# Mixer factors in PSUM and attention values that come out transposed

### Which function is being tuned?

```python
# 32 images, 64 tokens each, 1024 columns; attention has 32 heads of 32
A  = exp(A_abslog + 1j * A_phase);  dtA = log(A)                # (64, 64)
Cc = (x[..., 0] + 1j * x[..., 1]) * (A - 1) / dtA               # (32, 64, 64)
h  = 2 * real(einsum('chn,hnl->chl', Cc, exp(dtA[:, :, None] * arange(1024))))

q, k, v = heads(layernorm(h) @ wq.T, @ wk.T, @ wv.T);  rotate q, k
p = softmax(causal(q @ k.T / sqrt(32)))
h = h + (p @ v) @ wo.T

y = layernorm(h) @ dequant4(qweight, lut4).T + bias             # lut4 of 16 entries, bit planes
h = h + y
```

### What does the change do?

In the mixer's setup, the exponents' products move from GpSimd to VectorE. The `y` factors are written to four PSUM banks, and VectorE builds both power tables with one operand from there; GpSimd builds both halves of the coefficients instead of one half and `q2_pow`. In the attention, the probabilities are divided by their row sums before they are transposed (sum and reciprocal on VectorE, product on GpSimd). The value product now holds `v` as the weight and streams the probabilities, so that it puts out the transposed attention directly: the eight transposes of `o_n`, the `normalise` step and the column of ones in `v` go. `v` is written straight into its block layout by ScalarE and VectorE (two operations of 64 partitions where there was one of 128), and eight copies by DMA a turn go. The order of the turn on all engines is adapted, and the columns of `wo` are permuted on the host to match.

```diff
 # setup, VectorE (GpSimd's two products of the setup are removed)
+            V.tensor_tensor(powers, abslog.unsqueeze(2).broadcast_to(full), mults_s.unsqueeze(1).broadcast_to(full),
+                            ALU.mult).then_inc(S["logs_ready"], 1)
...
+            times_powers(COLS["x1"][0], L3, XC)
             dve.wait_ge(S["table_sin"], 13)
-            times_powers(COLS["y1"][0], L4, YC)
+            for name in ("y1", "y2"):
+                for half in range(2):
+                    hs = slice(half * T // 2, (half + 1) * T // 2)
+                    V.tensor_tensor(y_of(name, half), table[:, hs, col(name)], powers[:, hs, YC], ALU.mult).then_inc(S["table_ready"], 1)
 # mixer, VectorE
-                    V.tensor_tensor(w4, c_in[:, k, :, 0].unsqueeze(2).broadcast_to(sw), gp1[:, hs].unsqueeze(3).broadcast_to(sw),
-                                    ALU.mult).then_inc(S["w_mult"], 1)
-                    V.tensor_tensor(q1_pow[:, par].rearrange("p h (a b) -> p h a b", b=L4),
-                                    table[:, hs, col("x1")].unsqueeze(3).broadcast_to(sq),
-                                    table[:, hs, col("y1")].unsqueeze(2).broadcast_to(sq), ALU.mult).then_inc(S["q1_ready"], 1)
+                    for name, q, ready in (("1", q1_pow, "q1_ready"), ("2", q2_pow, "q2_ready")):
+                        V.tensor_tensor(q[:, par].rearrange("p h (a b) -> p h a b", b=L4),
+                                        table[:, hs, col("x" + name)].unsqueeze(3).broadcast_to(sq),
+                                        y_of("y" + name, half)[:, ys].unsqueeze(2).broadcast_to(sq), ALU.mult).then_inc(S[ready], 1)
 # mixer, GpSimd
-                    Gp.tensor_tensor(w_tmp[:, par]...c_in[:, k, :, 1]...gp2...).then_inc(S["wt_mult"], 1)
-                    Gp.tensor_tensor(q2_pow[:, par]...table x2...table y2...).then_inc(S["q2_ready"], 1)
+                    for part, gp, w, done in ((0, gp1, w_pow, "w_mult"), (1, gp2, w_tmp, "wt_mult")):
+                        Gp.tensor_tensor(w[:, par]...c_in[:, k, :, part]...gp...).then_inc(S[done], 1)
 # attention, TensorE
                 def prob_transposes(c):
-                    pe.wait_ge(S["s_exp"], 4 * t + c + 1)
+                    pe.wait_ge(S["s_normed"], 4 * t + c + 1)
...
                 def values_chunk(c):
-                                out_bank[r, 2 * j * VW:(2 * j + 2) * VW], p_t[:, c % 2, pp, j, r], v_bd[:, vp, i, :, pair]
+                        rows, at = slice(pair % 2 * T, pair % 2 * T + T), pair // 2 % 4 * P
+                        for i in range(IMGS):
+                            o = O_BANKS[c // 2][rows, at + i * T:at + i * T + T]
+                            for n, (pp, vp) in enumerate(((0, 0), (0, 1), (1, 0))):
+                                last = nc.tensor.matmul(o, v_bd[:, vp, i, pair], p_t[:, c % 2, pp, j, i * T:i * T + T],
+                                                        start=(n == 0), stop=(n == 2))
...
-                    transpose8(o_n, M[0], M[1], S["ot_pe"])
 # attention, VectorE: sum and reciprocal ahead of the transposes in place of normalise
+                def summed(c):
+                    dve.wait_ge(S["s_exp"], 4 * t + c + 1)
+                    V.reduce_sum(sums[:, c % 2], scores[:, c % 2], AX.X).then_inc(S["s_summed"], 1)
+                    dve.wait_ge(S["s_summed"], 4 * t + c + 1)
+                    V.reciprocal(inv[:, c % 2], sums[:, c % 2]).then_inc(S["inv_ready"], 1)
 # attention, GpSimd
+                def normed(c):
+                    pool.wait_ge(S["inv_ready"], 4 * t + c + 1)
+                    Gp.tensor_tensor(scores[:, c % 2], scores[:, c % 2], inv[:, c % 2].unsqueeze(2).broadcast_to([P, CH, T]),
+                                     ALU.mult).then_inc(S["s_normed"], 1)
 # v goes straight to its blocks (ScalarE the high part, VectorE the low part); stack_values is removed
+                for i in range(IMGS):
+                    last = nc.scalar.activation(v_block(0, i, half), v_image(bank, i), ACT.Copy, scale=XS / (XS * WS))
```

More of the change, by code:

```diff
@@ L150, in build @@
         scores = B(F32, 2, CH, T)
-        o_n = B(F32, L)
+        dq_term = B(F32, 2, HALF)
         o_t = B(F16, 2, KT, P)
@@ L173, in build @@
         mx = B(F32, 2, CH)
-        inv = B(F32, CH)
+        sums, inv = B(F32, 2, CH), B(F32, 2, CH)
         C = carver()
@@ L216, in wait_ahead, with y_of, v_block, v_image @@
             nc.vector.tensor_copy(carrier[0:1, 1:2], carrier[0:1, 0:1])
+        def y_of(name, half):
+            return banks[4 + 2 * (name == "y2") + half][:, :].rearrange("p (t n) -> p t n", n=L4)
+        def v_block(part, i, r):
+            return v_bd[r * T:r * T + T, part, i, :, r * HD:r * HD + HD]
+        def v_image(bank, i):
+            return bank[i * T:i * T + T, :].rearrange("p (h d) -> p h d", d=HD)
         def col(name):
@@ L306, in turn @@
                 sp.dma_start(h_res.rearrange("p (a l) -> p a l", a=L1), h0_rows[t]).then_inc(S["res_loaded"], 16)
-                if more:
-                    stack_values(t + 1)
-                else:
+                if not more:
                     prefetch_c()
@@ L467, in values_chunk @@
                     if c == 0:
-                        pe.wait_ge(S["v_stacked"], 16 * 8 * (t + 1))
-                    if c >= 1:
-                        pe.wait_ge(S["o_ready"], 4 * t + c)
+                        pe.wait_ge(S["dqt_lo"], t)
+                        pe.wait_ge(S["v_lo_ready"], 2 * t + 2)
+                    if c == 2 and qkv:
+                        pe.wait_ge(S["qt_lo"], 2 * u + 1)
                     for j in range(CH // 2):
                         pair = c * CH // 2 + j
[L473 to L477, removed]
+                        rows, at = slice(pair % 2 * T, pair % 2 * T + T), pair // 2 % 4 * P
[4 more added lines that the diff above has]
+                                                        start=(n == 0), stop=(n == 2))
                     last.then_inc(S["av_pe"], 1)
@@ L490, in body @@
                         pe.wait_ge(S["h1_ready"], 2 * t)
-                    product(G[1], x_t, Q, 1, S["q_pe"], FRONT)
+                    product(G[1], x_t, Q, 1, S["q_pe"])
                 if att and not qkv:
                     score_chunk(2)
+                    score_chunk(3)
                     prob_transposes(0)
-                    score_chunk(3)
+                    prob_transposes(1)
+                    values_chunk(0)
+                    prob_transposes(2)
+                    values_chunk(1)
+                    prob_transposes(3)
                 elif att:
@@ L500, in body @@
                 if qkv:
-                    product(G[1], x_t, Q, 1, S["q_pe"], BACK)
                     product(G[2], x_t, K, 0, S["k_pe"], FRONT)
-                if att:
-                    pe.wait_ge(S["dqt_lo"], t)
-                    values_chunk(0)
+                if att and qkv:
                     prob_transposes(1)
-                    if qkv:
-                        score_chunk(3)
+                    score_chunk(3)
                 if qkv:
                     product(G[2], x_t, K, 0, S["k_pe"], BACK)
+                    if att:
+                        values_chunk(0)
                     pe.wait_ge(S["q_rotated"], 4 * u + 4)
@@ L535, in body @@
                     transpose8(rot, M[2], M[3], S["kt_pe"])
-                    product(G[2], x_t, V, 1, S["v_pe"], FRONT)
+                    product(G[2], x_t, V, 1, S["v_pe"])
                 if att and not qkv:
@@ L689, in values_half @@
                 act.wait_ge(S["v_pe"], 2 * u + half + 1)
-                act.wait_ge(S["v_stacked"], 16 * 8 * u)
-                nc.scalar.activation(v_hi[:, 16 * half:16 * half + 16, 0:HD], bank[:, :].rearrange("p (h d) -> p h d", d=HD),
-                                     ACT.Copy, scale=XS / (XS * WS)).then_inc(S["v_hi_ready"], 1)
+                act.wait_ge(S["av_pe"], NCH * u)
+                if isinstance(u, int) and u == 0:
+                    act.wait_ge(S["zeros_ready"], 1)
+                for i in range(IMGS):
+                    last = nc.scalar.activation(v_block(0, i, half), v_image(bank, i), ACT.Copy, scale=XS / (XS * WS))
+                last.then_inc(S["v_hi_ready"], 1)
             def body(t, att, qkv, ln):
@@ L707, in p_hi, with o_hi @@
                                          ACT.Copy, scale=PS).then_inc(S["pt_hi"], 1)
+                def o_hi(half):
+                    if half == 0:
+                        act.wait_ge(S["wo_pe"], 2 * t)
+                    act.wait_ge(S["av_pe"], 4 * t + 2 * half + 2)
+                    nc.scalar.activation(o_t[:, 0, 4 * half:4 * half + 4].rearrange("p k t -> p (k t)"), O_BANKS[half][:, :], ACT.Copy,
+                                         scale=1.0 / PS).then_inc(S["ot_hi"], 1)
                 def dq_terms(v0, v1):
@@ L728, in body @@
                     exps(0)
+                    exps(1)
                     p_hi(0)
-                    exps(1)
-                    dq_terms(0, 2)
```

(97 more changed lines are left out.)

94 lines of the change are left out of this document (26 added, 68 removed).

### Where does the old version spend its time?

The page is one execution under the profiler, slowest core; times in us unless marked ns, Lnnn a source line. Parts: engine busy times, 40 slices in busy tenths (PEclk is TensorE's granted clock), DMA queues, the critical chain, the costliest instruction groups (busy, mean ns, idle before and its releaser), DMA issues.

```text
span 1212.5 us, 21773 instructions
## 1 busy us (share of the span) xinstructions
PE 1094.0 (90%) x7616; PEld 590.0 (49%) x7616; DVE 778.2 (64%) x1451; ACT 445.5 (37%) x729; POOL 467.6 (39%) x401
## 2 busy tenths in 40 slices
PE   0577397999999999999999999999999967999998
PEld 0465344545555455555545455454545534544554
DVE  8999576655748566574855657585574757655553
ACT  5233154525435253443625435362543522101100
POOL 2767201625436263453626435272543533000000
PEclk9988789999999999999999999999999977999999
DMA  2355365234251423424143252423424173221221
GB/s 93 123 185 191 124 179 137 41 93 84 61 120 26 106 48 84 94 60 109 31 101 61 74 112 42 106 36 96 78 62 106 27 201 122 79 103 71 104 104 52
DMA packets 171229, 112.95 MB, mean 93 GB/s; under 512 B 131008, under 2 KB 157760, under 8 KB 171200
## 3 DMA queue, kind: packets, MB, share of 16 engines
q1 hardware_dynamic: 171200, 112.58, 35.7%
HBM read 49.36 MB, written 29.10 MB: 65 GB/s over the span
## 4 chain that ended last, share of the span: by engine, by line
PE 46%; DVE 16%; SPq 12%; DMA 10%; issue 7%; POOL 3%; ACT 2%; DVEq 0%; ACTq 0%; POOLq 0%
PE bank L407 34%; SPq L280 10%; DMA s_work<-h_scratch 6%; DMA s_work<-in_qwords 4%; DVE s_work L1045 3%; PE bank L398 3%; POOL s_work L1253 3%; PE bank L461 2%; PE bank L476 2%; PE bank L385 2%; ACT s_work L717 2%; PE bank L386 2%; DVE s_work L926 2%; DVE s_weights L894 1%; DVE s_work L910 1%
## 5 line engine op out<-in xcount | busy, mean ns | idle before, releaser
L407 PE MATMUL bank<-s_weights,s_work 128*128 128x512 f16 x3840 | 867.2, 381 | 8.7 <-DVE s_work L926 5.3
L407 PEld LDWEIGHTS bank<-s_weights,s_work 128*128 128x128 f16 x3840 | 370.9, 98 | 430.2 <-DVE s_work L1065 8.7
L1253 POOL TENSOR_TENSOR s_work<-s_work 128x512 f32<-128x512 f32 x232 | 297.7, 1283 | 162.5 <-ACT s_work L717 146.5
L717 ACT ACTIVATE s_work<-s_work 128x512 f32<-128x512 uint16 x248 | 171.6, 717 | 69.1 <-DVE s_work L1045 37.2
L1257 POOL TENSOR_TENSOR s_work<-s_work 128x512 f32<-128x512 f32 x64 | 66.8, 1044 | 308.9 <-DVE s_work L989 308.9
L680 ACT ACTIVATE s_work<-bank 128x512 f16<-128x512 f32 x160 | 85.8, 586 | 175.0 <-PE bank L398 175.0
L926 DVE SCALAR_TENSOR_TENSOR s_work<-bank,s_work 128x512 f16<-128x512 f32 x160 | 102.7, 681 | 40.0 <-ACT s_work L680 39.8
L699 ACT ACTIVATE s_work<-s_work 128x512 f32<-128x512 f32 x64 | 40.1, 627 | 225.3 <-POOL s_work L1257 225.3
L1065 DVE SCALAR_TENSOR_TENSOR s_work<-bank,s_work 128x512 f32<-128x512 f32 x32 | 22.0, 686 | 129.3 <-DMA s_work<-h_scratch 127.5
L385 PE MATMUL bank<-s_work 128*128 128x256 f32 x128 | 47.8, 461 | 63.1 <-DVE s_work L917 61.7
L398 PE MATMUL bank<-s_ident,s_work 128*128 128x128 f32 x640 | 86.3, 280 | 14.1 <-DVE s_work L944 14.1
(11 more groups left out here) (90 smaller groups left out, 910.1 us busy)
## 6 DMA issues: line engine op xcount, KB each, us to landing
s_work<-h_scratch SPq DMA_DIRECT2D x48, 512.0 KB, 4.4
s_work<-s_work SPq DMA_DIRECT2D x384, 64.0 KB, 2.1
s_work<-in_w_t SPq DMA_DIRECT2D x32, 512.0 KB, 4.1
h_scratch<-s_work SPq DMA_DIRECT2D x32, 512.0 KB, 3.4
s_work<-s_work SPq DMA_DIRECT2D x128, 66.0 KB
out_h<-s_work SPq DMA_DIRECT2D x16, 512.0 KB, 2.9
wf_scratch<-s_work SPq DMA_DIRECT2D x15, 256.0 KB, 3.0
s_weights<-wf_scratch SPq DMA_DIRECT2D x4, 960.0 KB, 12.9
```

Source lines behind the costliest of these rows:

```text
L407: last = nc.tensor.matmul(bank[:, :], x[:, xp, k], w(k, wp, half), start=(k == 0 and n == 0), stop=(k == KT - 1 and n == 2))
L717: nc.scalar.activation(dq_term[:, v % 2] if v else dq_w, dq_mask[:, v % 4], ACT.Copy, scale=dq_lut[:, v:v + 1]).then_inc(S["dq_termed"], 1)
L1253: Gp.tensor_tensor(dq_w, dq_w, dq_term[:, v % 2], ALU.add).then_inc(S["dq_sum"], 1)
```

### How fast was the old version?

| what | value |
|---|---|
| time, median of three runs | 1215.8 us |
| profiled execution: its own time | 1214.23 us |
| profiled execution: span | 1212.5 us |
| TensorE matmul busy | 1094.0 us, 90% |
| TensorE weight loads busy (beside the matmuls) | 590.0 us, 49% |
| VectorE busy | 778.2 us, 64% |
| ScalarE busy | 445.5 us, 37% |
| GpSimd busy | 467.6 us, 39% |
| mean granted TensorE clock | 0.968 of full |

### Faster or slower?

Change in run time: +3.0%.

The changed kernel takes 1252.04 us (median of four runs, 1250.75 to 1253.05) against 1215.28 us before: the ratio is 1.0305, with a 95% interval of 1.0287 to 1.0324. It is slower by 37 us. The profiled execution took 1252.84 us, its span is 1251.1 us.

The account below looks back on a forecast made before the run. VectorE was taken to bound the mixer and TensorE the attention. From 1215.8 us, 21 (mixer) and 11 (attention: 17 for transposes, 6 given back) come off, giving about 1184 us, between 1160 and 1210.

Parts of the forecast that it names:

- Mixer: In the mixer, where VectorE is the limit: 1.3 us saved a chunk over 16 chunks, about 21 us.
- the addition and the split are shorter because GpSimd disturbs them less: In the mixer: GpSimd has less to do, shortening the two VectorE operations that stay by an estimated 0.6 us.
- TensorE, below full clock, would stop more gain: In the mixer: more than about 21 us isn't likely, since TensorE comes next, below full clock.
- the setup would break even: In the mixer's setup: VectorE takes over work but is disturbed less, so no net change.
- Attention, what leaves TensorE: In the attention, TensorE-bound: eight transposes a turn of 0.13 us go, over 16 turns 17 us.
- the new form of the value product: In the attention: it keeps its number of matmuls and nearly its columns, so no change was counted.
- Attention, what is added: In the attention: added VectorE, ScalarE and GpSimd work fits idle time; sum and product ahead of probability transposes cost 6 us.
- The way to a slower kernel that it named: In the attention: two transposes a turn each wait an extra 1.73 us, 52 us over 15 turns; 1230 us; slower: 0.13.

### Why was the prediction wrong?

It forecast 1184 us and a faster kernel; measured were 1252.0 us. The main cause of the outcome is that the division of the probabilities was moved into the first third of each turn, where VectorE was already as long as TensorE: with the sums, reciprocals and products left out, everything else of the change kept, the kernel takes 1152.3 us, so they cost about 100 us. Of these, 89 us are seen in the timeline of the changed kernel's 15 turns: 56 us in which TensorE waits for the first divided probabilities, and 34 us by which the matmuls right behind these waits are slower.

**Mixer: right in kind, too small.** The prediction gave it 21 us, by at most 1.37 us for a power table with one operand in PSUM. With the mixer's part of the change alone the kernel took 1178.5 us, 37 us less than before. The table takes 1.21 us, the addition of the coefficients 0.83 instead of 1.17 and the weight split 1.43 instead of 1.81; with two tables in place of operations of 2.03 and 1.39 us that is 6.4 - 4.7 = 1.7 us a chunk, 28 us over 16 chunks, where 1.3 us a chunk were predicted. That the addition and the split are shorter because GpSimd disturbs them less, as the prediction held, was not tried by itself; GpSimd was busy for 43 us over the chunks instead of 67. The prediction also held that TensorE, below full clock, would stop more gain, and that the setup would break even. In fact TensorE became busier in the stretch from 60 to 80 us (19.13 us instead of 16.20) at a granted clock of 0.94 instead of 0.85, its matmuls in the mixer went from 0.46 to 0.41 us, and the first of them starts at 32.8 instead of 37.3 us. From the first to the last of them it is 69.0 us instead of 97.9. These two are 33 of the 37 us; the rest was not traced.

**Attention, what leaves TensorE: the right kind, its size not shown alone.** The prediction took 17 us for the eight transposes. Against the kernel with the new mixer alone, the one without the division gained another 26 us; that also contains the old normalisation, which it leaves out, and waits such as the 3.2 us in 320 that the kernel before had. The prediction put the new form of the value product at nothing: a group of its 24 matmuls takes 0.58 us to the next start where it took 0.50, four times a turn, so about 5 us over the kernel go the other way.

**Attention, what is added: this step failed.** The prediction said that the added work of VectorE, ScalarE and GpSimd "fits into their idle time", without looking where in a turn that idle time lies, and gave back 6 us. VectorE is busy for 206 of 320 us, but its idle time lies elsewhere in the turn. Before the change it had, from the first to the last mask of the scores (the step that adds the causal mask), 15.2 us of work and waits, and TensorE needed the last mask 0.9 us after its end. With sums, reciprocals and products in place, but no transpose waiting for them, the stretch was 18.9 us long; with all of them left out it was 15.3 again. VectorE runs its queue in the written order, and in each of the three arrangements tried TensorE waited at some point of that stretch. As written, the first probability transposes wait 3.94 us in the turn read; with the first sum moved ahead of the expansion of the weight codes, the second ones wait 2.41 us (the kernel took 1245.3 us); with no transpose waiting for a division, the query transposes wait 2.23 us for the last mask (1242.5 us). What gave the time back was taking work or waits out of the stretch: with the weight codes loaded earlier, so that VectorE no longer waits 2.4 us for them, it was 1224.1 us, and without the division 1152.3.

**The way to a slower kernel that it named came near, undersized.** It held that the sums and products would come too late, and put two waits of 1.73 us in a turn at 1230 us, from the chain of sum and product. In the changed kernel it is one wait, of 3.94 us in the turn read, because the sum had to get through the queue first: in the next turn the exponentials were ready at 398.87 us and the sum started at 405.72. The chain is not the whole of it, since with no transpose waiting for it the kernel still took 1242.5 us.

**The clock was left out.** Behind 14 of the 15 waits the matmuls were slow for a while: in the turn read, 12 products take 4.87 us instead of 2.76, with the transposes and scores 2.82 us more; over the 15 turns this is about 34 us, for which the prediction had no term. With 16 matmuls that nobody reads put into each wait the products took 2.76 us again, and the granted clock of 280 to 600 us rose from 0.95 to 1.00; the kernel took 1244.2 us, as other waits grew. A page of the Trainium skill, "TensorE: Matmul & The Clock Gate", section "HAM oscillation — how this bites in real kernels", tells of a kernel that pays for the clock again after each of its waits; this case's trace agrees for those 14 waits, at 634 ns against 379 for one product, and not for the first, of 2.23 us, behind which the products took 2.76 us.

The steps together: 1215.3 - 37 (mixer) - 26 (the rest of the attention's change, without the division) + 100 (division) = 1252 us. The three are differences between the same measured times, so that the sum closes is no proof by itself.

### What carries over to other kernels?

Before moving work to an engine with idle time, take from the timeline the stretch between two points where the limiting engine needs it, and compare the work in that stretch with the slack at its end; a busy share over the whole kernel, here 64%, says nothing of it. When a wait moves on each time its releaser is moved, as it did twice here, suspect that the queue as a whole is too long there: take work out of the stretch, or a wait of the queue itself, rather than reorder. Price a wait of TensorE with the slow products behind it.

### What did the runs show of the hardware?

A VectorE operation of 1024 elements with both inputs in SBUF, beside GpSimd, took 1.212 to 2.962 us in the mixer (median 2.080); the same operation with one input in PSUM took 1.209 to 1.223 us over all 32, with GpSimd at work in between. In that same changed mixer an addition of 512 elements with both inputs in SBUF took 0.680 to 1.491 us. The Trainium skill, "SBUF — State Buffer", section "Who interferes with whom", states that VectorE and GpSimd share one pair of SBUF ports under an exclusive lock; the spread of the operations with both inputs in SBUF and the constancy of the one with an input in PSUM agree.

The low clock came after waits shorter than the 3.94 us too. With the weight codes loaded earlier the 12 products took 3.88 us in one turn after a wait of 2.40 us. With the first sum moved ahead they took 4.41 us after 2.41 us, and in the next turn of that run, after 2.46 us, 2.76. What decides between these was not tried.
